# Second attention of a fused early-fusion kernel: softmax denominators from TensorE instead of ScalarE and GpSimd, and a new order of the work around them

## The chip, the cores and the metric

One Trainium2 chip, one core of it. The metric is device time in microseconds (us) of one execution, the median of several. One core has TensorE (PE), VectorE (DVE), ScalarE (ACT), GpSimd (POOL) and the DMA queues of SyncE (SP) and POOL. Each engine works through its own queue in order and waits for the others by semaphores.

## The reference

32 sequences of 96 tokens with 256 features go through a patch embedding, a first attention, a second causal attention, a mixture of experts and further blocks. The change touches the second attention and the routing that follows it:

```python
q = split(h @ Wq + bq); k = split(h @ Wk + bk); v = split(h @ Wv + bv)   # 16 heads of 16
att = jnp.einsum('bhqd,bhkd->bhqk', q, k) / jnp.sqrt(jnp.float32(hd))
att = jnp.where(causal, att, -jnp.inf)
att = jax.nn.softmax(att, axis=-1)
y = jnp.einsum('bhqk,bhkd->bhqd', att, v)
x = x + (y @ Wp + bp)
logits = layernorm(x) @ gate_W + gate_b
top_v, top_i = jax.lax.top_k(logits, 2)       # then softmax(top_v), and each token goes to 2 of 8 experts
```

## The kernel before

The sequences are taken in G = 8 groups of GB = 4. The 16 heads of a group are NH = 16 tiles of 96 queries by 4 x 96 keys, handled in four steps s = 0 to 3 of ROWS = 4 heads. Every engine has a function `step(g, s, ...)` that writes out its order by hand; `body` strings the four steps together, groups 0 and 1 are peeled, and a `Fori` runs the others.

In step s of group g, PE starts all four score banks (line 1019 writes the causal mask into each, 1025 adds the products of queries and keys). DVE takes the maxima (1165), ACT the exponentials (1407, four instructions per head, each with `accum_out`, which adds an ACTIVATION_READ_ACCUMULATOR), DVE inverts the sums (1169), and POOL multiplies the probabilities by the inverse (`normalise`, 1345). PE transposes the four heads of the step before (`turned`, 1035), one bank for all, so that each head waits until ACT (1399, head 0) or DVE (1174, heads 1 to 3) has copied the one before. `values` (1048) multiplies the transposed probabilities by the values of a quad. Between them PE does the projections: `queries_keys` (990), `values_rows` (1000), `output` (1084), the transposes of the layer norm (`ln_tensor`, 243), `gate` (1061) and `prefix` (1072 and 1073). `columns` on ACT (1437) adds the bias of the values.

The residual and layer norm of a group come one group later: `output` on DVE (1256) adds the projection, statistics (182, 192), POOL computes the inverse deviation (`ln_pool_rstd`, 206 and 208), DVE the rows (226), POOL adds the residual stream (`ln_pool_add`, 234). Two groups later come the gate and the routing: DVE finds the top two, a prefix sum over tokens gives each its place (1180 to 1247), and POOL scatters the token numbers by eight indirect DMAs (`scatter`, 1354), then waits for them to land. POOL's queue thus holds, in this order, the bias add (1365), sixteen multiplications with the scatter among them, the wait for the scatter, and the residual add. After the last group a written-out tail routes groups 6 and 7; the expert stage begins after it.

PSUM banks 0 and 1 carry the projections in turn (`rp`, twelve items per group), 2 to 5 the scores, 6 the transposes, 7 the products with the values.

## Time and profile before

| | us |
|---|---|
| runs | 1913.88, 1916.43, 1918.82 (median 1916.43) |
| profiled execution, own time | 1924.67 |
| its span | 1922.7 |
| PE busy | 1628.9 (85%) |
| ACT busy | 850.1 (44%) |
| DVE busy | 793.1 (41%) |
| POOL busy | 710.3 (37%) |

Busy time counts instructions of each engine over the whole kernel, which has several stages with different limits. The second attention lies between about 571 and 998 us of the span. The granted clock of TensorE has two levels, 1.2 and 2.4 GHz; a mean of 0.82 of a stretch says that it ran at the lower level in 36% of it.

### The profile page before, as it was taken

The numbers are of one execution on the slowest core, as the hardware profiler recorded it, in microseconds if no ns is written. First come the engines' busy times: TensorE is split into PE (matmuls) and PEld (weight loads), VectorE is DVE, ScalarE is ACT, GpSimd is POOL, SyncE is SP. The second block draws the span as 40 slices with busy tenths as digits, with TensorE's granted clock in tenths as the row PEclk, the third lists the DMA queues.
The fourth block names the chain that finished last, engine by engine and source line by source line (L and its number), as shares of the span: only waits on it lengthen the run. The fifth ranks groups of instructions, "written<-read, shape, count | busy, mean of one in ns | idle before, by whom it ended". The sixth has DMA issues, their size and how long they took to land. (4 is left out here: it accounts for less than half of the span.)

```text
span 1922.7 us, 37325 instructions
## 1 busy us (share of the span) xinstructions
PE 1628.9 (85%) x11488; PEld 1199.2 (62%) x11489; DVE 793.1 (41%) x2099; ACT 850.1 (44%) x3258; POOL 710.3 (37%) x782
## 2 busy tenths in 40 slices
PE   7479999999968887778517999999955999679999
PEld 5346666666645665556407999999953555456666
DVE  6645666666644555565420000000024666531111
ACT  1147677777728666666203444444432444211110
POOL 3545656565524355555521111111114664500000
PEclk9789999999978878887658999999986999789999
DMA  5322222222200002010116545455545110000000
GB/s 180 130 77 60 59 58 57 61 58 57 59 16 14 30 18 73 27 68 17 61 60 229 181 177 189 175 184 189 174 122 144 35 34 17 0 1 9 16 16 25
DMA packets 77437, 151.88 MB, mean 79 GB/s; under 512 B 27009, under 2 KB 60097, under 8 KB 68881
## 3 DMA queue, kind: packets, MB, share of 16 engines
q1 hardware_dynamic: 67424, 134.23, 22.2%
q0 software_dynamic: 7760, 13.54, 2.2%
q10 hardware_dynamic: 2176, 3.15, 0.4%
q8 instruction: 42, 0.69, 0.2%
q14 instruction: 35, 0.28, 0.1%
HBM read 101.42 MB, written 17.98 MB: 62 GB/s over the span
## 5 line engine op out<-in xcount | busy, mean ns | idle before, releaser
L1621 PE MATMUL bank<-arena 128*128 128x128 f32 x1760 | 207.2, 277 | 0.0
L1621 PEld LDWEIGHTS bank<-arena 128*128 128x128 f32 x1760 | 202.7, 194 | 0.1
L1633 PE MATMUL bank<-arena 128*128 x880 | 198.9, 380 | 0.0
L1407 ACT ACTIVATE arena<-bank,arena 96x96 f32<-96x96 f32 x512 | 163.8, 347 | 64.8 <-DVE arena L1165 60.4
L766 POOL TENSOR_TENSOR arena<-arena 128x384 f32<-128x384 f32 x128 | 127.1, 999 | 170.5 <-PE bank L544 102.5
L420 ACT ACTIVATE arena<-bank,arena 96x96 f32<-96x96 f32 x512 | 164.4, 336 | 55.4 <-DVE arena L411 53.8
L1704 DVE TENSOR_TENSOR arena<-bank,arena 128x256 f32<-128x256 f32 x55 | 23.3, 424 | 392.2 <-PE bank L1633 392.2
L1589 POOL DMA_INDIRECT arena<-norm_rows,arena x55 | 52.4, 953 | 356.0 <-DMA arena<-token_list 356.0
L1633 PEld LDWEIGHTS bank<-arena 128*128 128x128 f32 x880 | 163.4, 191 | 19.7
L1738 ACT ACTIVATE arena<-bank,arena 128x128 f32<-128x128 f32 x440 | 125.4, 368 | 92.0 <-PE bank L1621 92.0
L1345 POOL TENSOR_TENSOR arena<-arena 96x384 f32<-96x384 f32 x128 | 104.5, 826 | 128.6 <-DVE arena L1169 126.1
L673 DVE TENSOR_TENSOR arena<-bank,arena 128x384 f32<-128x384 f32 x256 | 129.4, 547 | 20.0 <-PE bank L516 16.2
L2308 PE MATMUL bank<-arena 128*128 (+1 forms) x384 | 127.8, 495 | 1.7 <-PEq L1991 1.7
L1035 PE MATMUL bank<-arena 96*96 96x96 f32 x512 | 75.3, 277 | 59.3 <-DVE arena L1174 42.0
L1724 ACT ACTIVATE arena<-bank,arena 128x128 f32<-128x128 f32 x110 | 44.3, 454 | 180.2 <-PE bank L1607 180.2
L411 DVE TENSOR_REDUCE arena<-bank 96x4 f32<-96x384 f32 x128 | 65.2, 549 | 126.0 <-PE bank L544 122.5
L516 PE MATMUL bank<-arena 128*128 128x384 f32 x256 | 114.2, 531 | 0.6 <-ACTq L797 0.6
L432 POOL TENSOR_TENSOR arena<-arena 96x384 f32<-96x384 f32 x128 | 105.7, 836 | 23.0 <-DVE arena L427 22.2
L1407 ACT ACTIVATION_READ_ACCUMULATOR arena<-bank,arena 96x1 f32 x512 | 109.3, 214 | 0.0
L1035 PEld LDWEIGHTS bank<-arena 96*96 96x96 f32 x512 | 53.5, 141 | 89.5 <-issue 38.5
L2308 PEld LDWEIGHTS bank<-arena 128*128 128x128 f32 x384 | 74.3, 194 | 52.7 <-issue 4.4
L420 ACT ACTIVATION_READ_ACCUMULATOR arena<-bank,arena 96x1 f32 x512 | 103.8, 203 | 0.0
(225 smaller groups left out, 3056.8 us busy)
## 6 DMA issues: line engine op xcount, KB each, us to landing
arena<-in_W1b SPq DMA_DIRECT2D x55, 1028.0 KB, 4.7
arena<-arena SPq DMA_DIRECT2D x512, 48.0 KB, 2.0
arena<-in_W SPq DMA_DIRECT2D x8, 1024.0 KB, 5.7
expert_rows<-arena SPq DMA_DIRECT2D x55, 128.0 KB, 1.7
arena<-in_patches SPq DMA_DIRECT2D x8, 768.0 KB, 4.3
arena<-arena ACTq DMA_DIRECT2D x8, 384.0 KB, 2.9
arena<-arena SPq DMA_DIRECT2D x8, 384.0 KB, 2.8
norm_rows<-arena SPq DMA_DIRECT2D x8, 384.0 KB
```

The source lines that it names most:

```text
L420: last = nc.scalar.activation(prob[:, s, b, :], rs.bank(n)[0:T, b * T:(b + 1) * T], ACT.Exp, bias=mx[:, s, b:b + 1], accum_out=sm[:, s, b: ...
L432: nc.gpsimd.tensor_tensor(prob[:, s], prob[:, s], inv[:, s, :].unsqueeze(2).broadcast_to([T, GB, T]), ALU.mult).then_inc(att_norm, 1)
L516: r_.fill(nc.tensor.matmul(r_.bank(m)[:, 0:GT], w[("wuq", "wuk")[i]][:, c * P:(c + 1) * P], (cq, ckv)[i][:], start=True, stop=True), m)
L673: ins = nc.vector.tensor_tensor(dst[:, c % 2, i, :].rearrange("p (b t) -> p b t", b=GB), src, w[table][:].unsqueeze(1).broadcast_to([P, GB ...
L766: nc.gpsimd.tensor_tensor(rot[:, c % 2, x, :], prodC[:, c % 2, x, :], swapped[:, c % 2, x, :], ALU.add).then_inc(rotated[x], 1)
L1035: last = nc.tensor.transpose(rt.bank(n)[0:T, b * T:(b + 1) * T], prob2[:, n % RING2, b, :], ident[0:T, 0:T])
L1345: nc.gpsimd.tensor_tensor(prob2[:, s], prob2[:, s], inv2[:, s, :].unsqueeze(2).broadcast_to([T, GB, T]), ALU.mult).then_inc(att_norm, 1)
L1407: last = nc.scalar.activation(prob2[:, s, b, :], rs.bank(n)[0:T, b * T:(b + 1) * T], ACT.Exp, bias=mx2[:, s, b:b + 1], accum_out=sm2[:, s, ...
L1621: last = nc.tensor.matmul(r1.bank(m)[:, j * P:(j + 1) * P], W1s[:, s % AHEAD, at:at + P], xT[:, s % 2, k, :], start=(k == 0), stop=(k == K ...
L1633: last = nc.tensor.matmul(r2.bank(s)[:, 0:D], midT[:, s % 2, k, :], W2[:, bass.ds(e, 1), k, :], start=(k == 0), stop=(k == KH - 1))
L1738: last = nc.scalar.activation(midT[:, s % 2, c, :], r1.bank(m)[:, j * P:(j + 1) * P], ACT.Gelu, bias=W1s[:, s % AHEAD, KD * HID + c:KD * H ...
L2308: last = nc.tensor.matmul(ru.bank(m)[:, 0:GT], w_[:, k, c * P:(c + 1) * P], hnT[:, k, g, :], start=(k == 0), stop=(k == KD - 1))
```

## The change

POOL's multiplication, DVE's inverses and `accum_out` go. The denominators come from PE: a tile `half_ones`, with ones in the columns of one head of a pair, is multiplied by the same transposed probabilities as the values, into the second half of the bank. `values` works on two sequences of eight heads at a time (`half`), four calls per group, and DVE's new `columns` takes the reciprocal of a 128x192 tile of sums and multiplies the 128x192 columns by it. The bias of the values goes through the output projection once, ahead of the loop (two matmuls, one addition to `bpb`). All sixteen transposed heads of a group have buffers of their own. ACT copies heads 0 and 3 of a step, DVE heads 1 and 2.

The projections get another order in the steps; layer norm, gate and scatter all work on group g - 2: statistics in step 0, rows and transposes in step 1, gate in step 2, places in step 3. POOL's queue is now inverse deviation, bias add, residual add, and all eight scatter DMAs with the wait for them. SP stores rows and loads expert weights one group later. The tail has another order.

```diff
-GATE, V0, Q1, PREFIX, K1, V1, WP, Q0, K0, LNO = 0, 1, 2, 3, 4, 5, 6, 8, 9, 10
-TAIL_GATE, TAIL_PREFIX, TAIL_WP, TAIL_LN, LAST_GATE, LAST_PREFIX = 0, 1, 2, 4, 6, 7
-ra = ring(0, 2, 2, groups=1)
+Q1, V0, K1, LNO, GATE, Q0, V1, K0, PREFIX, WP = 0, 1, 2, 3, 5, 6, 7, 8, 9, 10
+TAIL_LN, TAIL_GATE, TAIL_WP, TAIL_PREFIX, LAST_LN, LAST_GATE, LAST_PREFIX = 0, 2, 3, 5, 6, 8, 9
+ra = ring(0, 2, 4, groups=1)
 rp = ring(0, 2, 12)
-rf = ring(0, 2, 8, groups=1)
+rf = ring(0, 2, 10, groups=1)
 rs = ring(2, ROWS, NH)
 rt = ring(6, 1, NH)
-rv = ring(7, 1, KD)
+rv = ring(7, 1, 2 * KD)
...
+def values_of(g, s):
+
+    return (g, 0, 0) if s == 3 else (g - 1, (s + 1) // 2, (s + 1) % 2)
...
             if g < G - 1:
                 next_slab(g)
-            after(g - 1)
-            if g >= 3 and g % 2:
-                load_w2((g - 3) // 2, g)
+            if g >= 4 and g % 2 == 0:
+                load_w2((g - 4) // 2, g - 1)
+        after(G - 2)
+        load_w2(G // 2 - 2, G - 1)
         after(G - 1)
         load_w2(G // 2 - 1, G)
         sp.wait_ge(zz_stored, 16 * G + 1)
...
+            rs.wait_drained(pe, g, n)
             rt.wait_free(pe, g, n)
             for b in range(GB):
                 last = nc.tensor.transpose(rt.bank(n)[0:T, b * T:(b + 1) * T], prob2[:, n % RING2, b, :],
...
-                rv.wait_free(pe, g, m)
+        def values(g, m, half):
+
+            i = 2 * m + half
+            rv.wait_free(pe, g, i)
+            if half == 0:
                 rp.wait_drained(pe, g, (V0, V1)[m])
-            pe.wait_ge(rt.drained[0], rt.before(g, ROWS * q + ROWS - 1) + 1)
-            for b in range(GB):
-                for r in range(ROWS):
-                    last = nc.tensor.matmul(
-                        rv.bank(m)[r * 2 * DM:(r + 1) * 2 * DM, b * T:(b + 1) * T], V2[:, m, b, r, par, :],
-                        probT2[:, (ROWS * q + r) % RING2, b * T:(b + 1) * T],
-                        start=(par == 0 and b == 0), stop=(par == 1 and b == GB - 1))
-            if par == 1:
-                rv.fill(last, m)
+                rt.wait_drained(pe, g, 2 * ROWS * m + 2 * ROWS - 1)
+            for bb in range(2):
+                b = 2 * half + bb
+                for par in range(2):
+                    for x in range(2):
+                        at = 2 * T * x + T * bb
+                        for r in range(ROWS):
+                            n = ROWS * (2 * m + par) + r
+                            last = nc.tensor.matmul(
+                                rv.bank(i)[r * 2 * DM:(r + 1) * 2 * DM, at:at + T],
+                                half_ones[:, par, :] if x else V2[:, m, b, r, par, :],
+                                probT2[:, n, b * T:(b + 1) * T],
+                                start=(bb == 0 and par == 0 and x == 0), stop=(bb == 1 and par == 1 and x == 1))
+            rv.fill(last, i)
...
                 b = 2 * j + bb
         def step(g, s, p1, p2, more):
             before = s >= 1 or p1
-            earlier = s >= 2 or p1
             if before:
                 gt, qt = quad_of(g, s - 1)
                 turned(gt, qt, 0)
             scores(g, s)
-            if s == 0:
+            if s == 2:
                 gate(g - 2, (rp, g, GATE)) if p2 else skip(g, [GATE])
-            if s == 1:
+            if s == 3:
                 prefix(g - 2, (rp, g, PREFIX)) if p2 else skip(g, [PREFIX])
-            if earlier:
-                values(*quad_of(g, s - 2))
             if before:
                 turned(gt, qt, 1)
+            if s < 2:
+                queries_keys(g, s, 1, (rp, g, (Q1, K1)[s]))
+            elif more:
+                queries_keys(g + 1, s - 2, 0, (rp, g, (Q0, K0)[s - 2]))
+            else:
+                skip(g, [(Q0, K0)[s - 2]])
+            if before:
+                turned(gt, qt, 2)
+            if s == 3 or p1:
+                values(*values_of(g, s))
+            if before:
+                turned(gt, qt, 3)
             if s == 0:
                 values_rows(g, 0, V0)
             elif s == 1:
-                queries_keys(g, 1, 1, (rp, g, K1))
...
-            elif s == 1:
-                values_rows(g, 1, V1)
-            elif s == 2:
-                output(g - 1, 1, (rp, g, WP + 1)) if p1 else skip(g, [WP + 1])
-            else:
-                queries_keys(g + 1, 1, 0, (rp, g, K0)) if more else skip(g, [K0])
-            if before:
-                turned(gt, qt, 3)
-            if s == 3:
-                ln_tensor(pe, rp, g, norm_index(g - 1), LNO) if p1 else skip(g, [LNO, LNO + 1])
+                for j in range(2):
+                    output(g - 1, j, (rp, g, WP + j)) if p1 else skip(g, [WP + j])
...
         for r in range(ROWS):
             turned(G - 1, QUADS_G - 1, r)
             if r == 1:
-                values(G - 1, QUADS_G - 2)
+                values(G - 1, 0, 1)
+        ln_tensor(pe, rf, 0, norm_index(G - 2), TAIL_LN)
+        values(G - 1, 1, 0)
+        values(G - 1, 1, 1)
         gate(G - 2, (rf, 0, TAIL_GATE))
-        values(G - 1, QUADS_G - 1)
-        prefix(G - 2, (rf, 0, TAIL_PREFIX))
         for j in range(2):
             output(G - 1, j, (rf, 0, TAIL_WP + j))
-        ln_tensor(pe, rf, 0, norm_index(G - 1), TAIL_LN)
+        prefix(G - 2, (rf, 0, TAIL_PREFIX))
+        ln_tensor(pe, rf, 0, norm_index(G - 1), LAST_LN)
         gate(G - 1, (rf, 0, LAST_GATE))
...
+            rv.wait_filled(v, g, q // 2 * 2 + 1 - 2 * KD)
+            rt.drain(nc.vector.tensor_copy(probT2[:, n, :], rt.bank(n)[0:T, 0:GT]), n)
+
+        def columns(g, m, half):
+
+            i = 2 * m + half
+            rv.wait_filled(v, g, i)
+            nc.vector.reciprocal(sums_inv, rv.bank(i)[:, 2 * T:4 * T]).then_inc(att_inv, 1)
+            v.wait_ge(att_inv, NH * G + 2 * KD * g + i + 1)
+            rv.drain(nc.vector.tensor_tensor(yT[:, m, half * 2 * T:(half + 1) * 2 * T], rv.bank(i)[:, 0:2 * T],
+                                             sums_inv, ALU.mult), i)
...
                 maximum(g, ROWS * s + r)
+                if before and r % 2 == 1:
+                    turned(gt, qt, (r + 1) // 2)
+            if s == 1 and p2:
+                norm_rows(g - 2)
+            if s == 2 and p2:
+                gate_top(g - 2, (rp, g, GATE))
+            if s < 3 and p1:
+                columns(*values_of(g, s))
             if s == 0 and p2:
-                gate_top(g - 2, (rp, g, GATE))
-            for r in range(ROWS):
-                if r and before:
...
-            if s == 2 and p1:
-                norm_stats(g - 1, (rp, g, WP))
+                norm_stats(g - 2)
+            if s == 2 and p2:
+                gate_index(g - 2)
+                gate_onehot(g - 2)
+            if s == 3 and p2:
+                gate_weights(g - 2)
+                gate_base(g - 2, (rp, g, PREFIX))
+                gate_rank(g - 2, (rp, g, PREFIX))
+                gate_place(g - 2)
+            if s == 3 and p1:
+                for j in range(2):
+                    output(g - 1, j, (rp, g, WP + j))
+            if s == 3:
+                columns(*values_of(g, s))
...
+        for r in range(1, 3):
             turned(G - 1, QUADS_G - 1, r)
-        route(G - 2, (rf, 0, TAIL_GATE), (rf, 0, TAIL_PREFIX))
+        columns(G - 1, 0, 1)
+        norm_stats(G - 2)
+        norm_rows(G - 2)
+        columns(G - 1, 1, 0)
+        columns(G - 1, 1, 1)
+        route_top(G - 2, (rf, 0, TAIL_GATE))
         for j in range(2):
             output(G - 1, j, (rf, 0, TAIL_WP + j))
-        norm_stats(G - 1, (rf, 0, TAIL_WP))
+        norm_stats(G - 1)
+        route_end(G - 2, (rf, 0, TAIL_PREFIX))
         norm_rows(G - 1)
-        route(G - 1, (rf, 0, LAST_GATE), (rf, 0, LAST_PREFIX))
+        route_top(G - 1, (rf, 0, LAST_GATE))
+        route_end(G - 1, (rf, 0, LAST_PREFIX))
...
-        def normalise(g, n):
-            s = n % RING2
-            pool.wait_ge(att_inv, seq2(g, n) + 1)
-            nc.gpsimd.tensor_tensor(prob2[:, s], prob2[:, s], inv2[:, s, :].unsqueeze(2).broadcast_to([T, GB, T]),
...
+        def scatter(g):
+            pool.wait_ge(pos_ready, g + 1)
+            pool.sem_inc(dma_turn, 1)
+            for b in range(GB):
                 for k in range(TOPK):
                     nc.gpsimd.indirect_dma_start(
                         list_d, bass.IndirectOffsetOnAxis(ap=pos[:, b, k:k + 1], axis=0),
                         ids_g[:, b:b + 1], None).then_inc(scattered, 16)
-
-        def scatter_end(g):
             pool.wait_ge(scattered, 16 * TOPK * GB * (g + 1))
             pool.sem_inc(places_free, 1)
-        def body(g, p1, p2):
-            for s in range(QUADS_G):
-                if s == 0:
-                    nc.gpsimd.tensor_tensor(xres[:, g], xres[:, g],
-                                            c2["bpb"].unsqueeze(1).broadcast_to([T, GB, D]),
-                                            ALU.add).then_inc(bp_added, 1)
-                if s == 3 and p1:
-                    ln_pool_rstd(pool, norm_index(g - 1), twice=False)
-                for r in range(ROWS):
-                    normalise(g, ROWS * s + r)
-                    if p2 and s >= 2 and r % 2 == 1:
-                        b = 2 * (s - 2) + r // 2
-                        scatter(g - 2, [b])
+        def body(g, p2):
             if p2:
-                scatter_end(g - 2)
-            if p1:
-                ln_pool_add(pool, True, g - 1, norm_index(g - 1))
+                ln_pool_rstd(pool, norm_index(g - 2), twice=False)
+            nc.gpsimd.tensor_tensor(xres[:, g], xres[:, g], c2["bpb"].unsqueeze(1).broadcast_to([T, GB, D]),
+                                    ALU.add).then_inc(bp_added, 1)
+            if p2:
+                ln_pool_add(pool, True, g - 2, norm_index(g - 2))
+                scatter(g - 2)
...
+        ln_pool_rstd(pool, norm_index(G - 2), twice=False)
+        ln_pool_add(pool, True, G - 2, norm_index(G - 2))
         ln_pool_rstd(pool, norm_index(G - 1), twice=False)
+        scatter(G - 2)
         ln_pool_add(pool, True, G - 1, norm_index(G - 1))
-        scatter(G - 1, range(GB))
-        scatter_end(G - 1)
+        scatter(G - 1)
...
-                                            bias=mx2[:, s, b:b + 1], accum_out=sm2[:, s, b:b + 1])
+                                            bias=mx2[:, s, b:b + 1])
...
             if s == 0:
-                values_rows(g, 0, V0)
                 queries(1, (rp, g, Q1))
             elif s == 1:
                 keys(1, (rp, g, K1))
+            elif s == 2 and more:
+                queries(0, (rp, g, Q0))
+            elif s == 3 and more:
+                keys(0, (rp, g, K0))
+            if before:
+                turned(gt, qt, 3)
+            if s == 0:
+                values_rows(g, 0, V0)
+            elif s == 1 and p2:
+                ln_scalar(act, rp, g, norm_index(g - 2), LNO, 2)
+            elif s == 2:
                 values_rows(g, 1, V1)
-                if p1:
-                    columns(g - 1, 1)
-            elif s == 3:
-                if more:
-                    queries(0, (rp, g, Q0))
-                    keys(0, (rp, g, K0))
-                columns(g, 0)
-                if p1:
-                    ln_scalar(act, rp, g, norm_index(g - 1), LNO, 2)
```

## Rows read from the trace of the kernel before

**Rows 1.** Windows of the groups: stretch, us, PE, PEld, DVE, ACT, POOL busy, clock, DMA.

```profile
571.50:608.50 37.00, 30.02 (x309) 22.00 (x310) 14.86 (x41) 26.91 (x142) 14.34 (x18) 0.78 0.04 12
608.50:644.00 35.50, 30.15 (x411) 22.80 (x410) 20.71 (x58) 28.58 (x146) 17.46 (x20) 0.98 0.07 22
644.00:692.70 48.70, 39.78 (x431) 31.42 (x430) 26.41 (x92) 29.75 (x148) 23.61 (x26) 0.82 0.09 26
...
787.40:884.50 97.10, 75.17 (x860) 56.99 (x858) 55.54 (x184) 58.86 (x295) 52.76 (x57) 0.86 0.14 45
...
928.20:997.80 69.60, 22.30 (x152) 17.96 (x152) 17.80 (x90) 4.70 (x11) 25.57 (x26) 0.52 0.24 83
```

**Rows 2.** Timeline of PE, one step of group 4: start, duration, what.

```profile
724.13 1.89 PE L1084 MATMUL bank<-arena 128*96 128x256 f32 x8
...
740.28 0.81 PE L1019 MATMUL bank<-arena 96*96 96x384 bf16 x4
...
743.35 0.87 PE L1048 MATMUL bank<-arena 96*32 96x96 f32 x32
744.15 0.54 PE L1035 MATMUL bank<-arena 96*96 96x96 f32 x4
744.52 1.91 PE L1000 MATMUL bank<-arena 128*96 128x128 f32 x16
...
746.61 1.48 PE L990 MATMUL bank<-arena 128*128 x4
...
755.17 0.87 PE L1035 MATMUL bank<-arena 96*96 96x96 f32 x4 [5.98 <-POOL arena L1345]
```

**Rows 3.** Timeline of POOL, the wait in the same step.

```profile
749.62 2.34 POOL L234 TENSOR_TENSOR arena<-arena  x1 [6.45 <-DMA token_list<-arena]
```

**Rows 4.** Windows of a low and a high stretch of the clock.

```profile
755.00:764.00 9.00, 8.83 (x84) 6.27 (x84) 4.15 (x16) 5.04 (x31) 3.21 (x5) 0.50 0.59 233
766.00:776.00 10.00, 8.81 (x114) 6.87 (x112) 6.19 (x17) 6.79 (x36) 4.25 (x6) 1.00 0.11 39
```

**Rows 5.** Timeline of ACT, exponentials of one head.

```profile
744.24 0.34 ACT L1407 ACTIVATE arena<-bank,arena 96x96 f32<-96x96 f32 x1
744.46 0.21 ACT L1407 ACTIVATION_READ_ACCUMULATOR arena<-bank,arena 96x1 f32 x1
744.56 0.34 ACT L1407 ACTIVATE arena<-bank,arena 96x96 f32<-96x96 f32 x1
```

**Rows 6.** DVE: a timeline row of the maxima, then groups of lines by form.

```profile
741.98 1.95 DVE L1165 TENSOR_REDUCE arena<-bank 96x4 f32<-96x384 f32 x4 [3.36 <-PE bank L1025]
...
L1704 DVE TENSOR_TENSOR arena<-bank,arena 128x256 f32<-128x256 f32 x55 | 23.3, 424 | 392.2 <-PE bank L1633 392.2
...
L1215 DVE RECIPROCAL arena<-arena 96x4 f32 x6 | 1.0, 174 | 1.8 <-DVE arena L1214 1.8
L1214 DVE TENSOR_SCALAR arena<-arena 96x4 f32<-96x4 f32 x7 | 1.0, 138 | 0.0
```

**Rows 7.** Timeline of the tail, DVE: last chain of places of group 6.

```profile
942.99 0.16 DVE L1214 TENSOR_SCALAR arena<-arena 96x4 f32<-96x4 f32 x1
...
946.36 0.17 DVE L1247 COPY arena<-arena 96x4 int32<-96x4 int32 x1
```

**Rows 8.** Timeline of the tail, POOL and DVE: both scatters.

```profile
947.43 0.92 POOL L1354 DMA_INDIRECT token_list<-arena  x1 [5.01 <-DVEq L1248]
...
962.38 0.20 POOL L206 TENSOR_TENSOR arena<-arena 96x4 f32<-96x4 f32 x1 [5.47 <-DMA token_list<-arena]
...
963.86 1.38 DVE L226 TENSOR_SCALAR arena<-arena 96x256 f32<-96x256 f32 x4 [10.71 <-issue]
...
977.15 0.97 POOL L1354 DMA_INDIRECT token_list<-arena  x1 [9.49 <-DVEq L1248]
```

**Rows 9.** Timeline of the embedding: POOL's addition beside DVE's rows.

```profile
74.73 2.33 POOL L234 TENSOR_TENSOR arena<-arena  x1
74.81 2.40 DVE L223 TENSOR_SCALAR arena<-arena 96x256 f32<-96x256 f32 x1 [0.36 <-POOL arena L215]
```

More of the change, by code:

```diff
@@ L1077, in output @@
                     if j == 0:
[L1078 to L1079 removed]
+                        rv.wait_drained(pe, g, 2 * KD - 1)
                     r_.wait_free(pe, gg, i)
@@ L1141, in _ @@
                 pe.wait_ge(t2, 5)
+                ra.wait_free(pe, 0, 2)
+                for k in range(KD):
+                    last = nc.tensor.matmul(ra.bank(2)[0:T, 0:D], bvT[:, k, :], wB["wp2"][:, k, :],
+                                            start=(k == 0), stop=(k == KD - 1))
+                ra.fill(last, 2)
+                ra.wait_free(pe, 0, 3)
+                pe.sem_inc(ra.filled[1], 1)
+                pe.sem_inc(ra.drained[1], 1)
                 body(0, False, False, True)
```

111 lines of the change are left out of this document (44 added, 67 removed).

## The prediction

> **What bounds the kernel now.** I read the windows first, cut at the first mask of step 0 of each group [rows 1]. Group 0 takes 37.0 us, group 1 35.5, group 2 48.7, groups 3 and 4 together 94.7 (from 692.7 to 787.4), groups 5 and 6 97.1, group 7 43.7 to its last exponential at 928.2, and the tail 69.6. So a group costs 12 us more once the routing of two groups back runs beside it. In group 2 PE is busy 39.8 of 48.7 us and its clock is 0.82 of full: neither PE alone nor another engine (the next is ACT with 29.8) fills the time.
>
> Then the timeline of PE [rows 2] shows two things. It stands 5.98 us in front of a transpose until POOL's multiplication is done, and after that the same transposes last 0.87 us instead of 0.54. The first comes from POOL's queue: the wait for the scatter (6.45 us) and two additions of 2.34 lie ahead of the next multiplication [rows 3]. The second is the clock: after that wait it stands at the lower level for 9 us though PE is busy 8.83 of them, and is back at the higher one in a later window, with PE busy 8.81 of 10 [rows 4]. A stretch of 9 us at half speed does 4.5 us of work. At 0.82 a group spends 36% of its time, 17 us, at the lower level; those are about two such stretches, each behind a wait of some microseconds.
>
> **PE's work, at the high clock.** From starts and durations in rows 2: masks and scores 1.7 (740.28 to the maximum at 741.98), values 0.8 per call, transposes 0.35 per head, value rows 1.75, queries or keys 1.35, an output 1.75, the gate 1.5 (in the gap before 743.35), prefix 0.8 and layer norm 1.1 by the same width of work. A group: 4 x 1.7 + 4 x 0.8 + 16 x 0.35 + 2 x 1.75 + 4 x 1.35 + 2 x 1.75 + 1.5 + 0.8 + 1.1 = 31.4. The change doubles the 4 calls of values (32 instead of 16 products each): + 3.3, so 34.7. Were PE never to wait, that is the floor.
>
> **ACT.** An exponential starts every 0.32 us, and the read of the accumulator comes 0.22 after it [rows 5]. Without the read the spacing is between 0.22 and, if nothing is gained, 0.32. I take 0.23, nearest to the read's own start. Sixteen per step: 3.7 instead of 5.1 us. The copy of head 3 now stands behind the exponentials and the copy of keys (1.1), and PE's next step waits for it: 0.7 + 3.7 + 1.1 + 0.4, then a transpose and the scores, is 8.0 us. Only step 1 is as short as that.
>
> **DVE.** Four maxima 1.95 [rows 6]. A `columns` is a reciprocal and a product of 128x192 from PSUM. The product is 0.36 by the 128x256 row with 0.42. The reciprocal is bounded below by the same 0.36; above by the small ones: 4 elements cost 0.174 against 0.138 for a scalar operation of the same size, 9 ns more each, which over 192 is 1.7 more, so 2.05. I take 1.7, since that row is the only one with the operation itself; `columns` is then 2.05. The Trainium skill, "VectorE: DVE Perf Modes", section "First, the fixed hardware budget", says the reciprocal is an iterative divide with a repeat count of 8; were that eight cycles an element it would be on the side of the long one, and no row has a wide reciprocal to show it. DVE has about 29 us in a group, so either end hides in the loop but for 0.8 us in step 0; in the tail two stand bare.
>
> **The loop that I expect to bind.** Count from the end of the scores of step 3.
> 1. DVE does four maxima and two copies, 3.4, then the chain from weights to places. In the tail it lasts 3.5 with a wait of 0.5 for PE in it [rows 7], so 3.0: places ready at 6.4.
> 2. POOL starts 0.9 later, and from the first of eight DMAs to the next work is 14.95 in the tail [rows 8]; with the wait of 6.45 seen in the loop 15.9. POOL is free at 23.2. In the old order six of the eight DMAs lay between multiplications; now nothing shares that time.
> 3. The inverse deviation takes 1.5 (962.38 to 963.86): 24.7.
> 4. DVE's rows take 1.4 alone. But POOL's next instruction is the bias add of 2.34, and in the embedding, where an addition of POOL starts 0.08 before DVE's rows, DVE's first one lasts 2.40 instead of 0.33 [rows 9]. So 2.4 + 1.0: rows ready at 28.1. With no such collision it would be 26.1.
> 5. Transposes of the layer norm, one transpose, scores: 1.1 + 0.35 + 1.7, scores of step 2 end at 31.2.
> 6. Step 2 with the gate: 1.5 + 4 x 0.35 + 1.35 + 1.7 + 1.75 + 1.7 = 9.4. The loop closes at 40.6.
>
> PE without this wait would need 11.1 in step 3 (two outputs, the second bank freed by the keys' copy 0.7 late), 8.5 in step 0, 8.0 in step 1 and 9.4 in step 2: 37.0. So it stands about 4.4 us in step 1, in one piece, waiting for rows. By rows 2 and 4 such a wait brings the lower clock: one stretch of 9 us, 4.5 us more, in step 2, which is in the loop. Period 45. Before it was 48 on the mean of groups 3 to 6 (191.8 / 4).
>
> The Trainium skill, "SBUF — State Buffer", section "Who interferes with whom", says a DVE operation with at most one SBUF input, outside the two-port modes, is not held up by POOL. By that `columns` stays free of POOL's two additions; were it held too, another 2.3 us would hide in step 1. No run here shows it yet.
>
> **The sum, against the profiled 1924.67** (span 1922.7, 2.0 around it), which lies 8.2 above the median:
> - group 0: steps 7.5 + 8 + 7.5 + 8.4 = 31.5, -5.5
> - group 1: 34.8, -0.7
> - group 2 (no scatter before it): 37 + 1 for clock, 38.0, -10.7
> - groups 3 to 6: 4 x (45 - 48), -12
> - group 7: 1.7 + 20.1 to the scores of step 2 + 12.3 + 4.4 = 38.5, -5.2
> - before the loop: memsets, halves of ones, bias product, +0.8. The wait for the constants hides most; a bare one would be 2.
> - the tail. Layer norm of group 6 now lies in it too. From the last scores (last exponential at 4.4): POOL is bound by the scatter of group 5 until 23.2, rows 26.2; then in line, PE at the lower clock as before: transposes 1.5, values 3.0, columns 2.1, values 3.0, columns 2.1, outputs 5.6, addition 0.7, statistics 2.0, places 3.0, start 0.9: 50.2. Scatter 15.0, residual add 2.4: the scatter of group 7 begins at 67.7, which is 63.3 behind the last exponential. Before it was 977.15 - 928.2 = 48.9. So +14.4. With the short reciprocal +11.5.
>
> Together -18.9: 1905.8 in a profile, or from the median 1916.4 - 19 = **1897 us**.
>
> **Rivals.**
> A, the forecast: -19, from -8 to -30 with the reciprocal (3), the length of the low stretch (2 us a group) and the tail (5) at their ends. 0.47.
> B, the clock stays high, or POOL and DVE do not collide. For it: group 1 before, dense with short waits, has 0.98 [rows 1]; without the collision the wait shrinks to 2.4. Period 38.6 to 41: another 4 to 6 in five groups, -39 to -49. Against: one wait of 4 us in each group. 0.30.
> C, only the tail grows: the loop gains half of what I say, the tail gives it back: within 5 of before. 0.10.
> D, slower. PE has 3.3 us more in a group, and the clock is its price. If the lower level holds for as long as before, 17 us and more of a group, instead of 9, the period is 49 to 50. The forecast turns where the period passes 48.8 (19 / 5 = 3.8 above 45). At 20 us low: 45 + 5.5 = 50.5, +27, 1925. For it: PE before is low 36% of the time with less to do; against it: the two waits of a group become one. 0.13.
> That the accumulator's read costs nothing would take away only about 5, since exponentials bind just groups 0 and 1; it is inside A.
>
> What a measurement of this kernel can tell from no change is about 0.3%, 5.7 us. Faster by more: A, B and a little of C, 0.79; within it 0.09; slower 0.12. The range takes in A and the nearer part of B, up to C: 1868 to 1913. A's own range is 1886 to 1908.
>
> **What the profile of the changed kernel would show.** Groups of 44 to 46 us from group 3 on, group 2 at 38. PE's longest wait in each, 4 to 5 us, stands before the layer norm's transposes, released by DVE's rows, one of which lasts about 2.4. POOL waits 6 us for token_list, with PE not waiting on POOL. Exponentials every 0.23. The reciprocal 1.7 us or 0.36. Clock 0.88 to 0.9 in a group. The scatter of group 7 starting 63 us after the last exponential. I am wrong if PE's waits are gone but the clock is still 0.82, or if DVE's maxima start late in most steps, which would make DVE the bound.

## The result and the profile after

The changed kernel takes 1905.35 us (median of 13 runs, 1897.78 to 1913.45), the kernel before 1920.83 (13 runs beside them). The ratio is 0.9921, 95% interval 0.9901 to 0.9941: 15 us faster. The profiled execution took 1900.58 us (span 1898.8), 24.1 less than the one before. It lies 5 below its median, the one of before 4 above, so the two profiles show 9 us more between them than the medians do.

The windows of the groups after, cut at the same instruction as in [rows 1]; the last two are group 7 up to its last exponential and the part from there to the next stage. Columns: stretch, length, busy time of PE, PEld, DVE, ACT, POOL, granted clock, DMA share, GB/s.

```profile
571.00:603.80 32.80, 26.53 (x309) 19.51 (x310) 12.80 (x25) 21.91 (x80) 4.65 (x2) 0.85 0.04 14
603.80:641.30 37.50, 34.01 (x530) 26.49 (x529) 17.63 (x32) 22.94 (x82) 0.00 (x0) 0.91 0.04 12
641.30:677.70 36.40, 33.83 (x560) 26.69 (x558) 27.82 (x81) 24.33 (x85) 7.42 (x6) 1.00 0.12 35
677.70:721.30 43.60, 37.42 (x558) 29.70 (x557) 27.22 (x81) 24.55 (x85) 13.61 (x13) 0.92 0.09 27
721.30:762.90 41.60, 35.31 (x559) 27.61 (x558) 29.32 (x81) 24.44 (x85) 13.35 (x13) 0.96 0.22 79
762.90:801.60 38.70, 34.82 (x558) 26.98 (x557) 28.23 (x81) 24.45 (x85) 13.32 (x13) 1.00 0.10 31
801.60:845.00 43.40, 37.30 (x560) 28.99 (x558) 28.20 (x81) 24.55 (x85) 13.40 (x13) 0.92 0.22 76
845.00:884.40 39.40, 34.31 (x533) 27.79 (x531) 26.83 (x70) 22.54 (x82) 11.66 (x11) 0.83 0.09 22
884.40:975.70 91.30, 28.26 (x295) 23.08 (x293) 29.02 (x116) 4.39 (x9) 29.28 (x30) 0.57 0.26 64
```

The account in us, before to after: group 0 36.9 to 32.8, group 1 35.5 to 37.5, group 2 48.7 to 36.3, groups 3 to 6 together 191.8 to 167.3, group 7 43.9 to 39.4, the tail 69.4 to 91.4, all the rest -2.4. The attention's loop gave 44 us, the tail took 22 back. PE is busy 33.8 us in group 2, where the clock is 1.00 and the first scatter starts only in the last 2 us, and 37.4 in group 3 with the same instructions at 0.92.

PE's timeline of the changed kernel, rows with a long wait (in brackets, with its releaser) from groups 3 and 4:

```profile
686.04 0.25 PE L1063 MATMUL bank<-arena 96*32 96x96 f32 x1 [2.44 <-issue]
...
740.18 0.88 PE L243 MATMUL bank<-arena 96*128 96x96 f32 x8 [3.00 <-DVE arena L226]
```

And two windows, the stretch that follows each of these waits:

```profile
687.00:693.00 6.00, 5.69 (x44) 5.51 (x44) 3.48 (x10) 0.74 (x2) 0.00 (x0) 0.50 0.00 0
740.50:744.00 3.50, 3.50 (x43) 2.69 (x45) 1.25 (x2) 1.83 (x3) 2.25 (x1) 0.57 0.55 152
```

The forecast's wait for the rows (740.18) is there in one of the groups 3 to 6, and again in group 7 (2.60 us at 862.73, the lower clock from 864 to 877). In group 3 it is another one: PE stands in the middle of its values with nothing that the profile shows to wait for ("issue"), and the lower clock follows that. Group 6 has a stall of the same kind (1.58 us at 810.37) and then a wait of 1.88 us for a transposed copy of DVE (818.09), and the clock is low from 819.5 to 826. Group 5 has no wait above 1.21 us, a clock of 1.00, and takes 38.7 us.

How far can one profile be trusted for a group? Two kernels further below, `w2_late` and `tail_order`, leave the loop as it is. Their groups 3 to 6 take 44.4, 44.6, 40.8 and 42.0 us, and 43.8, 44.5, 40.7 and 41.3, on the mean 43.0 and 42.6 where this profile has 41.8; their group 7 takes 38.6 and 36.3 where it has 39.4. Group 5 of both:

```profile
768.95:809.75 40.80, 36.44 (x558) 28.67 (x557) 27.25 (x81) 24.55 (x85) 13.32 (x13) 0.96 0.10 29
766.00:806.60 40.60, 36.36 (x558) 28.50 (x557) 27.22 (x80) 24.55 (x85) 13.27 (x13) 0.96 0.10 29
```

So a single group moves by some 3 us without any edit to it, and the mean of four by about 1.

The scatter that POOL issues at the end of group 2's loop turn and that reaches into group 3, the rows that answer to [rows 8]:

```profile
675.90 1.16 POOL L1393 DMA_INDIRECT token_list<-arena  x1 [17.25 <-DVEq L1274]
...
684.71 0.92 POOL L1393 DMA_INDIRECT token_list<-arena  x1 [0.30 <-issue]
693.61 0.20 POOL L206 TENSOR_TENSOR arena<-arena 96x4 f32<-96x4 f32 x1 [7.97 <-DMA token_list<-arena]
```

PE's stall ends at 686.04, 0.4 us behind the end of the eighth issue (684.71 + 0.92).

### The profile page after: what moved, and what is told of

The parts are those of the page before. It is cut to its first block and busy times, and to the rows that moved or that the text cites. A ratio compares the mean times of both kernels' runs of the same rounds, so it can differ in the third digit from the quotient of the medians.

```text
span 1898.8 us, 38689 instructions
## 1 busy us (share of the span) xinstructions
PE 1619.6 (85%) x12516; PEld 1196.8 (63%) x12517; DVE 804.9 (42%) x2010; ACT 810.8 (43%) x2762; POOL 605.3 (32%) x654
## 5 line engine op out<-in xcount | busy, mean ns | idle before, releaser
L421 ACT ACTIVATE arena<-bank,arena 96x96 f32<-96x96 f32 x512 | 164.8, 335 | 55.1 <-DVE arena L412 53.6
L1437 ACT ACTIVATE arena<-bank,arena 96x96 f32<-96x96 f32 x512 | 121.2, 357 | 64.8 <-DVE arena L1185 64.8
L1752 ACT ACTIVATE arena<-bank,arena 128x128 f32<-128x128 f32 x110 | 44.5, 454 | 192.1 <-PE bank L1635 192.1
L412 DVE TENSOR_REDUCE arena<-bank 96x4 f32<-96x384 f32 x128 | 65.2, 549 | 127.8 <-PE bank L545 124.2
L517 PE MATMUL bank<-arena 128*128 128x384 f32 x256 | 113.9, 529 | 0.6 <-ACTq L798 0.6
L433 POOL TENSOR_TENSOR arena<-arena 96x384 f32<-96x384 f32 x128 | 105.8, 836 | 24.5 <-DVE arena L428 23.8
L421 ACT ACTIVATION_READ_ACCUMULATOR arena<-bank,arena 96x1 f32 x512 | 103.5, 202 | 0.0
L1393 POOL DMA_INDIRECT token_list<-arena x64 | 59.4, 928 | 131.2 <-DVEq L1274 114.1
L569 PE MATMUL bank<-arena 128*128 128x384 f32 x256 | 94.3, 491 | 1.3 <-ACTq L835 1.3
L2372 ACT ACTIVATE arena<-bank 128x384 f32<-128x384 f32 x48 | 23.6, 492 | 163.1 <-PE bank L2336 163.1
L1185 DVE TENSOR_REDUCE arena<-bank 96x4 f32<-96x384 f32 x128 | 64.7, 546 | 55.6 <-PE bank L1035 51.9
```

The costliest lines, as they stand in the source:

```text
L421: last = nc.scalar.activation(prob[:, s, b, :], rs.bank(n)[0:T, b * T:(b + 1) * T], ACT.Exp, bias=mx[:, s, b:b + 1], accum_out=sm[:, s, b: ...
L433: nc.gpsimd.tensor_tensor(prob[:, s], prob[:, s], inv[:, s, :].unsqueeze(2).broadcast_to([T, GB, T]), ALU.mult).then_inc(att_norm, 1)
L517: r_.fill(nc.tensor.matmul(r_.bank(m)[:, 0:GT], w[("wuq", "wuk")[i]][:, c * P:(c + 1) * P], (cq, ckv)[i][:], start=True, stop=True), m)
L569: last = nc.tensor.matmul(acc.bank(j)[:, 0:GT], w["woT"][:, c, j * P:(j + 1) * P], oT[:, c % 2, :], start=(c == 0), stop=(c == NCH - 1))
L1437: last = nc.scalar.activation(prob2[:, s, b, :], rs.bank(n)[0:T, b * T:(b + 1) * T], ACT.Exp, bias=mx2[:, s, b:b + 1])
```

## Experiments

All ratios are to the kernel before, run beside each kernel; differences "against the changed kernel" are differences of ratios to 0.9921, times 1920, and uncertain by 6 to 8 us, by 11 to 13 for `pool_busy`, `landing_late`, `bias_late`, `tail_order` and `before_short`, whose intervals are wider. Windows and rows hold for the one profiled execution. The code cuts show the lines that matter and not the whole edit.

### 1. The sums on TensorE, twice

```diff
-for x in range(2):
+for x, more in ((0, 0), (1, 0), (1, 1)):
```

> The changed kernel with every matmul of the halves of ones issued twice: 32 more records of 96 columns in each call of the values, which took 1.53 us for 64 of them, so 96 should take about 2.25 us, 0.72 more in each of 32 calls, 23 us in all (the sums come out doubled, so the attention's output is half of the reference's). Theory A, the groups are now paced by TensorE's own instructions: groups 3 to 6 grow from 41.8 to 44 or 45 us each and the kernel by 18 to 25 us. Theory B, the groups are paced by POOL's scatter and the deviation behind it, with slack on TensorE: the groups stay within 1 us, the kernel grows by 3 to 6 us.

Measured 0.9926 (0.9900 to 0.9952): 1 us more than the changed kernel, although each call of the values takes 2.19 us and not 1.53. Windows of groups 3, 4 and 5:

```profile
678.80:724.80 46.00, 39.14 (x687) 31.61 (x685) 28.03 (x81) 24.45 (x85) 13.71 (x13) 0.93 0.09 26
724.80:766.80 42.00, 38.90 (x686) 31.15 (x685) 27.38 (x81) 24.44 (x85) 13.36 (x13) 0.96 0.23 78
766.80:807.30 40.50, 37.38 (x686) 29.59 (x685) 28.51 (x81) 24.55 (x85) 13.36 (x13) 1.00 0.10 29
```

Groups 3 to 6 take 43.0 us on the mean, within what the unedited loop takes (41.8 to 43.0), for 2.6 us more of PE; the profiled execution is 10.7 us longer, the medians give 1, uncertain by 6. Theory A asked for 18 to 25. PE's new work goes largely into waits: before the output's matmuls of group 4 PE waits 0.50 us for ACT's keys, where the changed kernel waits 1.16. So PE's own work is not what the sum of the changed kernel is made of. A second set of sums is nearly free; that the first one was too is inferred from it, since no run takes it out.

### 2. The reciprocal, twice

```diff
+nc.vector.reciprocal(sums_again, rv.bank(i)[:, 2 * T:4 * T])
 nc.vector.reciprocal(sums_inv, rv.bank(i)[:, 2 * T:4 * T]).then_inc(att_inv, 1)
```

> The changed kernel with the 128x192 reciprocal issued twice (the first result goes to an unused tile): 1.36 us more on DVE in each of 32 places, 43.5 us of DVE time. Theory A, DVE paces the groups: the kernel grows by 35 us or more. Theory B, DVE has slack in the loop and is late only where TensorE waits for a row or a transposed copy: 0.5 to 1.5 us a group and 3 us in the tail, so 8 to 15 us in all.

Measured 0.9969 (0.9944 to 0.9994): 9 us more than the changed kernel for 43 us more of DVE. Theory B. The changed kernel's own row for it, of groups 3 to 6 (mean in ns):

```profile
L1197 DVE RECIPROCAL arena<-bank 128x192 f32<-128x192 f32 x16 | 21.7, 1356 | 14.9 <-PE bank L1063 9.8 <-remote 4.3 <-DVE arena L1282 0.8
```

### 3. One scatter of eight, and POOL's time without the transfers

```diff
-for b in range(GB):
-    for k in range(TOPK):
+for b in range(1):
+    for k in range(1):
```

> The changed kernel with one of the eight scatters of each group issued and seven left out (the lists of tokens come out incomplete, the work behind them is otherwise the same in size): POOL is free 8.6 us earlier in each group. Theory A, POOL's scatter sets the period of the groups as forecast, and the stalls of TensorE marked as issue (2.4 us in group 3, 1.6 in group 6) come from the eight software transfers issued beside it: the stalls are gone, the clock stays at 1.00, groups 3 to 6 fall from 41.8 to 38 us each, and with some 22 us from the tail the kernel falls by 35 to 45 us. Theory B, the groups are paced by TensorE and by waits on ACT and DVE: groups 3 to 6 stay above 40.5 us, the kernel falls by 20 to 28 us, nearly all of it behind the last exponential.

Measured 0.9628 (0.9600 to 0.9655): 56 us less than the changed kernel, more than either theory gave; the groups are as theory A has them. In the profile the groups 3 to 6 take 36.8 us each, four times the same, the last 33.2, the tail 68.6.

```profile
676.40:713.20 36.80, 33.80 (x559) 26.68 (x558) 27.95 (x81) 24.26 (x85) 6.90 (x5) 1.00 0.11 33
```

PE waits 3.0 us in such a group (36.8 - 33.8), none for "issue", and no stretch has a low clock. The scatter costs the loop 5 to 6 us a group (41.8 to 43.0 less 36.8). That it is POOL's time alone did not follow, so the time was put back without the transfers:

```diff
+for k in range(46):
+    nc.gpsimd.tensor_tensor(spin[:, k, :], pows[:, 1, :], pows[:, 2, :], ALU.add).then_inc(spun, 1)
```

> As one_place (one of eight scatters issued, 1855 us), but with 46 additions of 96x4 on POOL ahead of it, some 0.19 us each, 9 us in place of the 8.6 us of the seven scatters left out: POOL is as busy as in the changed kernel, and the transfers are missing. Theory A, it is POOL's time that delays the deviation and the rows behind it: groups 3 to 6 come back from 36.8 to 40 us or more. Theory B, it is the software transfers themselves (TensorE's and ACT's stalls marked as issue, the lower clock behind them): the groups stay at 36.8 to 37.5 us. The part behind the last exponential grows in both, by 12 to 20 us.

Measured 0.9838 (0.9776 to 0.9900), 40 us more than `one_place`: theory A. The 46 additions took 7.0 us and not the 9 expected; with the one transfer and its landing POOL is free again 13.8 to 14.9 us after their start (in the changed kernel 14.5 to 17.7). Groups 3 to 6 take 43.0, 37.4, 42.6 and 43.1. The PE rows of the wait in groups 3 and 4, and windows of both groups and of the stretch behind the first wait:

```profile
692.42 0.88 PE L243 MATMUL bank<-arena 96*128 96x96 f32 x8 [2.69 <-DVE arena L226]
...
734.54 0.94 PE L243 MATMUL bank<-arena 96*128 96x96 f32 x8 [1.22 <-DVE arena L226]
...
676.40:719.40 43.00, 38.30 (x567) 30.40 (x564) 29.27 (x81) 24.44 (x85) 14.01 (x52) 0.88 0.09 27
719.40:756.80 37.40, 33.83 (x568) 26.62 (x564) 28.27 (x81) 24.33 (x85) 13.87 (x52) 1.00 0.25 88
...
696.00:704.00 8.00, 8.00 (x72) 6.40 (x75) 3.32 (x11) 4.34 (x17) 0.00 (x0) 0.50 0.14 40
```

This is the forecast's mechanism without the seven transfers. A wait of 2.69 us for the rows, and behind it the lower clock with PE busy 8.00 of 8 us; it lasted some 10 us, and the group is 6.2 us longer. The group with a wait of 1.22 has no low stretch and is 0.6 longer. The other two long groups have waits of 2.27 and 2.85.

### 4. POOL free sooner, all transfers kept

```diff
 ln_pool_rstd(pool, norm_index(g - 2), twice=False)
+landed(g - 3)          # wait for the eight scatters of the group before, then places_free
```

> The changed kernel with POOL's wait for the landing of a group's eight scatters moved behind the next group's deviation: all transfers stay, POOL is free 5 to 8 us earlier for the deviation. Theory A (POOL's time): groups 3 to 6 fall from 41.8 to 37 to 38.5 us, 15 to 22 us for the loop, and 4 to 6 us in the tail where the deviation of group 6 waited 6.7 us for the landing: 20 to 28 us less than the changed kernel. Theory B (the transfers themselves): the loop stays within 1 us a group, only the tail gains: 4 to 8 us.

Measured 0.9844 (0.9785 to 0.9903), 15 us less than the changed kernel, uncertain by 12. In the profile groups 3 to 6 have no part in it: they take 41.9, 42.9, 39.0 and 44.3 us, as in the changed kernel. The tail takes 85.4 (-6.0). The last group takes 35.3 (-4.1), but without any edit to it it took 36.3 in `tail_order`, so that part isn't shown to be a gain. POOL now waits for DVE's mean and not for the landing, and the waits for the rows are 1.3 us or less. But group 3 has PE's other stall:

```profile
684.09 0.24 PE L1063 MATMUL bank<-arena 96*32 96x96 f32 x1 [2.20 <-issue]
684.74 0.24 PE L1063 MATMUL bank<-arena 96*32 96x96 f32 x1 [0.40 <-issue]
...
676.00:717.90 41.90, 35.96 (x559) 28.29 (x557) 27.34 (x81) 24.45 (x85) 13.65 (x13) 0.96 0.10 28
```

Theory B, then, for the loop, as far as its length goes. Experiments 3 and 4 together: POOL's time without the transfers holds three groups of four above 42 us, and with the landing wait out of the way the loop with all its transfers stays as long as it was, with other waits of PE in it. Only the one in group 3 has the mark "issue" and 2.20 us. In group 4, the one with the longest stretch of lower clock (10 us), it follows two waits of 1.12 and 1.27 us, for a copy and for the rows. That the transfers themselves do this is not shown: POOL still needs 9.7 us to issue them.

### 5. The bias out of the rows' way

```diff
-nc.gpsimd.tensor_tensor(xres[:, g], xres[:, g], bpb, ALU.add)
 ln_pool_add(pool, True, g - 2, norm_index(g - 2))
+nc.gpsimd.tensor_tensor(xres[:, g], xres[:, g], bpb, ALU.add)
```

> The changed kernel with POOL's addition of the projection's bias moved from before the rows of the norm to behind POOL's residual addition: the rows on DVE (L226) meet no addition of POOL and take 0.35 us each, not 0.67. Theory A, the rows block the loop as forecast: they come 1.0 to 1.3 us earlier in each of six groups, 4 to 8 us in all. Theory B, the wait only passes to ACT's keys or the transposed copies: within 2 us of the changed kernel.

Measured 0.9888 (0.9830 to 0.9946): 6 us less, uncertain by 12, so neither theory is excluded. The collision itself is settled: the row of DVE over groups 2 to 6, in the changed kernel and in this one (mean in ns):

```profile
L226 DVE TENSOR_SCALAR arena<-arena 96x256 f32 x20 | 11.3, 623 | 0.7 <-POOL arena L208 0.7
...
L226 DVE TENSOR_SCALAR arena<-arena 96x256 f32 x20 | 6.9, 404 | 0.5 <-POOL arena L208 0.5
```

In the changed kernel the first of a group's four rows is the long one, 1.01 us in group 2, 2.35 in group 4, 1.41 and 1.28 in groups 5 and 6; the others take 0.40. In group 3 DVE comes when POOL's addition is over, and all four take 0.40.

### 6. The running sum back in the exponentials

```diff
-bias=mx2[:, s, b:b + 1])
+bias=mx2[:, s, b:b + 1], accum_out=sm2[:, s, b:b + 1])
```

> The changed kernel with the running sum kept in each of ACT's exponentials (into a tile that nobody reads), so that one costs 0.32 us again where it costs 0.23: 1.5 us more of ACT in each of 32 steps, 47 us in all. Theory A, ACT is not on the path of the loop except at the keys that the output waits for (1.16 us a group) and the transposed copies: the kernel grows by 8 to 20 us. Theory B, the shorter exponentials are the gain of the change: it grows by 30 us or more and stands above the kernel before.

Measured 1.0126 (1.0092 to 1.0160): 39 us more than the changed kernel, and slower than the kernel before. Theory B. ACT's timeline in group 3, PE's in groups 3 and 4, and a window behind the second wait:

```profile
735.66 0.34 ACT L1438 ACTIVATE arena<-bank,arena 96x96 f32<-96x96 f32 x1 [1.29 <-DVE arena L1186]
735.90 0.19 ACT L1438 ACTIVATION_READ_ACCUMULATOR arena<-bank,arena 96x1 f32 x1
735.99 0.32 ACT L1438 ACTIVATE arena<-bank,arena 96x96 f32<-96x96 f32 x1
...
740.72 1.27 ACT L1453 ACTIVATE arena<-bank,arena 128x384 f32<-128x384 f32 x2
...
742.04 1.20 PE L1099 MATMUL bank<-arena 128*96 128x256 f32 x3 [2.61 <-ACT arena L1453]
...
766.23 0.81 PE L243 MATMUL bank<-arena 96*128 96x96 f32 x4 [2.27 <-ACT arena L1453]
...
767.00:775.00 8.00, 8.00 (x64) 6.42 (x63) 2.11 (x5) 3.93 (x19) 0.00 (x0) 0.50 0.13 39
```

The sixteen exponentials of a step end 1.45 us later, ACT's keys stand behind them, and the output's matmuls, whose bank the keys must free, wait 2.61 us instead of 1.16: all of the 1.45 arrives. The layer norm's transposes wait for the keys of step 1 in the same way, 2.27 us where the changed kernel has 0.8 or none. Behind each such wait comes a stretch of lower clock. Groups 3 to 6 take 48.1, 47.4, 44.1 and 47.4 us, group 1 44.2, group 2 46.9.

### 7. The kernel before with the same savings

```diff
-nc.gpsimd.tensor_tensor(prob2[:, s], prob2[:, s], inv2[:, s, :]..., ALU.mult)
+nc.gpsimd.tensor_tensor(inv2[:, s, :], inv2[:, s, :], inv2[:, s, :], ALU.mult)
```

> The kernel before with POOL's product of each of the second attention's 32 score tiles a group shrunk from 96x384 to a 96x4 one (the probabilities are then not divided by their sums), everything else as it was, the order of the kernel before included. Theory A, POOL's products held up the loop: the groups fall from 48 to 40 us or less, the kernel by 45 to 65 us, more than the change itself brought, since no sums are added to TensorE. Theory B, it was the order of gate, norms and prefix sums, which this kernel keeps: the groups stay above 45 us, the kernel falls by less than 20 us.

(A group has 16 such tiles, not 32.) Measured 0.9887 (0.9864 to 0.9910): 22 us less than the kernel before, between the two theories. Groups 3 to 6 take 44.6 us on the mean, before 48.0. Then also without `accum_out`:

> before_no_norm (POOL's products shrunk) and, besides, the exponentials of the second attention without their running sum (0.23 us each, not 0.32; the sums are a constant): the order of the kernel before, with both savings of the change and without its matmuls of ones and its wide reciprocals. Theory A, the two savings are the whole gain and the new order brings nothing in the loop: groups 3 to 6 take 38 us or less, and with the short tail of the kernel before (69 us) the kernel comes out below 0.965 of the kernel before. Theory B, the order of gate, rows and prefix sums of the kernel before keeps TensorE waiting (its transposes wait 2.0 to 2.5 us for DVE's copies twice a group and more): groups 3 to 6 stay above 41 us, the kernel at 0.975 or more.

Measured 0.9812 (0.9758 to 0.9866): 14 us less again, uncertain by 11. But of that the loop with the scatter has little, 1.2 us a group: groups 3 to 6 take 43.5, 43.2, 43.8 and 43.1. Theory B. Group 2, before the first scatter, falls from 47.7 to 36.8. POOL's and PE's timeline in group 4:

```profile
725.29 2.34 POOL L234 TENSOR_TENSOR arena<-arena  x1 [6.96 <-DMA token_list<-arena]
727.59 2.34 POOL L1366 TENSOR_TENSOR arena<-arena 96x1024 f32 x1
729.88 0.65 POOL L1346 TENSOR_TENSOR arena<-arena 96x4 f32<-96x4 f32 x4
...
730.21 0.87 PE L1035 MATMUL bank<-arena 96*96 96x96 f32 x4 [5.13 <-POOL arena L1346]
```

The products are down to 0.2 us, and PE still waits 5.13 us, because they stand in POOL's queue behind the wait for the landing and two additions, as in [rows 2, 3]. So here it is the place in the queue, not the length. But this is one group of four, and in `before_no_norm`, with the same place, PE waits nowhere in groups 3 to 6 for POOL. Length and place both cost: the shorter products alone gave the 22 us. The new order removes this wait and has 41.8 to 43.0 us a group with 2.6 us more work on PE, where this kernel has 43.4; more than that no run says of the order's worth. The tail of this kernel is 68.7, and in all it beats the changed kernel by 21 us, uncertain by 11.

### 8. The tail

```diff
 after(G - 1)
+sp.wait_ge(places_free, G + 1)     # all scatters have landed
 load_w2(G // 2 - 1, G)
```

> The changed kernel with the last load of two experts' W2 (two transfers of 1024 KB, issued at 953.3 us while the last eight scatters are under way) held until those have landed. Theory A, the loads hold up the last scatters: from the last issue at 957.7 to the next stage it takes 18.0 us, in the kernel before, where the loads came before, 11.1 us; the difference of 5 to 7 us goes. Theory B, it is the stage's end itself (stores, code) that takes the time: within 2 us.

Measured 0.9888 (0.9855 to 0.9921), 6 us less, uncertain by 7. The traces say it more sharply. From the start of the last scatter's issue to the next stage it takes 13.2 us (963.76 to 976.96), in the changed kernel 19.0 (956.77 to 975.74), in the kernel before 12.0:

```profile
963.76 0.92 POOL L1394 DMA_INDIRECT token_list<-arena  x1 [0.30 <-issue]
...
976.96 0.17 DVE L1696 TENSOR_SCALAR arena<-arena 96x8 f32<-96x8 f32 x1 [22.70 <-PEq L947]
```

The transfers of the scatter are packets of the queue q0. Of its 256 packets, 128 start behind the end of the last issue in the changed kernel (from 957.7 us on), and 32 in `w2_late` (from 964.7 on), as in the kernel before:

```profile
q0 software_dynamic: 128, 0.00, 0.5%
...
q0 software_dynamic: 32, 0.00, 0.2%
```

Theory A: SP's loads of 2 MB were in the way of the scatter's writes.

The order of the tail, with values ahead of the layer norm's transposes (the output also goes ahead of the gate, and DVE's order follows):

```diff
-ln_tensor(pe, rf, 0, norm_index(G - 2), TAIL_LN)
 values(G - 1, 1, 0)
 values(G - 1, 1, 1)
+ln_tensor(pe, rf, 0, norm_index(G - 2), TAIL_LN)
```

> The changed kernel with another order behind the last group alone: values of the second half and the projection's output of group 7 ahead of group 6's gate, the statistics of group 6 between two copies, rows of group 7 ahead of the places of group 6. The loop stays as it is. TensorE has nothing to do from 894.8 to 906.5 us in the changed kernel; with the two calls of values in that gap the output starts at 908 and not 918, group 6's places are there at 922 and not 930.6, and the second scatter follows: 7 to 10 us less than the changed kernel. If instead POOL's landing waits alone set the tail (they stay), less than 3 us.

Measured 0.9884 (0.9828 to 0.9940), 7 us less, uncertain by 11; the tail in the profile is 86.8 instead of 91.4.

All of it, with a second tile of places for the last group:

```diff
-route_end(G - 1, (rf, 0, LAST_PREFIX))
+route_end(G - 1, (rf, 0, LAST_PREFIX), pos_last, ids_last)
...
 scatter(G - 2)
...
-scatter(G - 1)
+scatter(G - 1, pos_last, ids_last)
+landed(G - 1)
```

> The changed kernel with the landing wait and the bias moved as in landing_late and bias_late, the last W2 load held back, the order of tail_order, and for the last group a second tile of places, so that its scatters need not wait for the landing of the group before. The single edits measured 15, 6 and 7 us against the changed kernel; the group-7 scatter should start right behind group 6's (9.8 us), some 15 us earlier than now, and the W2 load be out of its way (6 us). Expected 0.972 of the kernel before, 36 to 44 us less than the changed one, if the gains add up; 0.98 if the lower clock behind the issue stalls takes back what the loop gives.

Measured 1881.66 us, 0.9786 (0.9758 to 0.9814): 26 us less than the changed kernel, the fastest of the kernels that leave nothing out. The tail did as expected: 69.3 instead of 91.4. In the timeline of POOL, changed kernel first, the inverse deviation of group 6, first transfer of group 6, first and last transfer of group 7:

```profile
903.59 0.19 POOL L206 TENSOR_TENSOR arena<-arena 96x4 f32<-96x4 f32 x1 [6.73 <-DMA token_list<-arena]
...
930.58 0.97 POOL L1393 DMA_INDIRECT token_list<-arena  x1 [2.40 <-DVEq L1274]
...
948.20 0.92 POOL L1393 DMA_INDIRECT token_list<-arena  x1 [0.94 <-DVEq L1274]
...
956.77 0.92 POOL L1393 DMA_INDIRECT token_list<-arena  x1 [0.30 <-issue]
```

and with all edits:

```profile
890.22 0.21 POOL L206 TENSOR_TENSOR arena<-arena 96x4 f32<-96x4 f32 x1
...
915.89 0.97 POOL L1395 DMA_INDIRECT token_list<-arena  x1 [3.43 <-DVEq L1276]
...
934.30 0.92 POOL L1395 DMA_INDIRECT token_list<-arena  x1 [0.30 <-issue]
```

The sum of the single gains did not come. The loop kept its stalls: groups 3 to 6 take 42.5, 37.8, 40.5 and 44.0, 41.2 on the mean. And in this profile the stages behind the tail take 931.4 us, in the changed kernel 923.1, though nothing in them was edited. Windows of the same 150 us of work, from 503 us behind the tail, in this kernel and in the changed one:

```profile
1450.00:1600.00 150.00, 135.76 (x591) 83.50 (x589) 102.02 (x226) 62.52 (x98) 88.75 (x74) 0.93 0.08 23
...
1478.70:1628.70 150.00, 126.71 (x594) 78.33 (x593) 110.12 (x230) 63.64 (x99) 96.42 (x76) 0.98 0.08 23
```

The clock is 0.93 here and 0.98 there; why these stages got another clock, no run says. Of the two outcomes expected, the result is nearer the second.

## Why the prediction came out as it did

The forecast was -19 us and 1897; measured -15 beside the kernel before and 1905, inside the range. The total is near by luck, because two errors in it cancelled: up to the last exponential the profiles give 44 us and not 34, the tail took 22 and not 14.

- **PE's work.** 34.7 us a group forecast, 33.8 measured at a clock of 1.00; a call of the values is 1.53 us, not 1.7. Right in size. That it would set only a floor was right: doubling the sums cost 1 us in the median, uncertain by 6.
- **The exponentials.** Spacing 0.23 forecast, 0.23 measured (15 rows in 3.53 us, the last of them 0.36 long). Their worth was the step that failed: "would take away only about 5". Put back into the changed kernel, the read costs 39; taken out of the old order it gave 14. The text gave ACT's time to groups 0 and 1 alone because POOL's loop was to hold the others, with slack for ACT. But ACT's keys stand behind the exponentials in steps 1 and 3, PE waits bare for them in both, and 1.45 us more there is passed on in full and lifts the waits to 2.3 and 2.6 us, where the lower clock follows. The forecast's own ACT chain of step 1, worked out for 0.32 as well, gives 9.4 us and not 8.0; that it held a bare wait was not followed up.
- **`columns`.** 2.05 forecast, 1.36 + 0.36 = 1.72 measured. It hides in the loop as the forecast said; a second reciprocal, 43 us of DVE in 32 calls, costs 9. The rule that the Trainium skill gives in "VectorE: DVE Perf Modes", section "First, the fixed hardware budget", an iterative divide, had put it on the long side of the bounds; the trace agrees: 7.1 ns an element (1356 / 192) beside 1.9 for the product (358 / 192).
- **POOL's loop.** 15.9 us from the first scatter to the next work, 14.5 to 17.7 measured. The rows' collision with the bias add is there, the first row 2.35 us long where 2.40 was forecast, and moving the add takes the mean row from 0.62 to 0.40 us. A wait of about 4.4 us in each group was too much, and more than the forecast's own sums give (40.6 - 37.0 = 3.6): 3.00 in group 4, 2.60 in group 7, at most 1.2 in groups 3, 5 and 6. `pool_busy` shows the mechanism clean, with 2.3 to 2.9 us in three groups of four.
- **`columns` beside POOL.** The forecast leant on "SBUF — State Buffer", section "Who interferes with whom", of the Trainium skill, that a DVE operation with at most one SBUF input, outside the two-port modes, is left alone by POOL. The trace agrees: in group 2 of the changed kernel a reciprocal that runs from 655.93 beside POOL's addition from 656.29 lasts 1.34 us, the others 1.36.
- **The lower clock.** One stretch behind one wait, as forecast, but in two of the groups 3 to 6 not behind the wait foreseen, and in group 5 none. The 9 us of [rows 4] were put into every group; measured are 6.8, 3.4, 0 and 6.8 us in groups 3 to 6 and 13.7 in group 7. By estimate, 4.3 us at half speed on the mean cost 2.1 and not 4.5, which would be most of the 3.2 by which the period came out shorter. The forecast did not have the stalls marked "issue". [Rows 1 to 9] show none of them; in the trace of before they are 0.8 us at most.
- **Period.** 45 forecast, 41.8 measured (43.0 and 42.6 in the two other profiles of the same loop), between A and rival B. Group 1, forecast at -0.7, grew by 2.0: PE is busy 34.0 us in it and not 30.2, and its clock is 0.91 where it was 0.98.
- **The tail.** The scatter of group 7 was to start 63.3 us behind the last exponential; it starts 63.9 behind it (948.20 - 884.35). What lies behind that start was not looked at: the change moves SP's load of the last two experts next to the last scatter, and that is 7 us (19.0 against 12.0). This is the second step that failed, a DMA moved past a queue and costed at nothing.
- **Rivals.** D, slower through more PE work, falls with `sums_twice`. C has a core of truth: half of the loop's gain went into the tail. B is what group 5 shows, 38.7 us at a clock of 1.00, though in the two other profiles of this loop it takes 40.8 and 40.7.

Not settled: what the stalls marked "issue" are. They appear, from 0.8 to 3.8 us long, in the profiles of the kernels that issue eight transfers a group, and in groups 3 to 6 of neither of the two that issue one. In all eight kernels of the new order that have all transfers and the short exponentials the longest, 2.2 to 3.8 us, stands in group 3. Whether PE's instructions come late because of the transfers, no row says; no packet that loads code is in the trace between 676 and 690 us, around the stall of 686.04.

## What to carry to other kernels

When an engine's work is shortened, follow what stands behind it in its queue to the first wait of the bounding engine that it releases: here 0.09 us per exponential, sixteen in a row with a copy behind them, was worth 39 us in one order and 14 in the other, and the multiplications on POOL counted for their place behind a landing wait as well as for their length. Where the bounding engine's clock falls after a wait of some microseconds, cost each wait with the stretch behind it, and expect that removing one of two such waits may leave the period where it was, as `landing_late` did. After moving work by a group, write the tail out anew, the DMA queues included: it is cheap to repair (22 us here), and a wait for the landing of a transfer belongs as late in a queue as the reuse of its buffer allows.

## What the hardware showed that was not expected

- Stalls of PE without a releaser while POOL issues indirect transfers or waits for them to land, 2.44 and 1.58 us in the changed kernel, up to 3.77 with the sums doubled. With one transfer of eight there are none in groups 3 to 6.
- A wide reciprocal from PSUM costs 1.36 us for 128x192, 3.8 times the product of the same shape.
- Two transfers of 1024 KB beside eight scatters, which move less than 0.01 MB, put off the stage behind them by 6 to 7 us (19.0 us from the last issue against 13.2 and 12.0).
- Single waits of PE of 1.22 us (`pool_busy`) and 2.08 us (`before_no_norm`, at 753.90) were followed by no low clock; behind each wait of 2.2 us and more in groups 0 to 7 of these profiles stood 3.4 to 13.7 us of it. Below that it goes either way: 1.88 us was followed by a stretch of 7 us, 1.19 in `tail_order` (at 815.01) by 3.4, 1.80 in the kernel before by none.
